# Two recurrent products of a GRU stage written as halves of 64 columns

## The chip, the cores and the metric

The kernel runs on one core of a Trainium2 chip. Its time is the device time of one execution in microseconds (us); of several runs the median is taken. The engines are TensorE (PE, with its weight loads shown apart as PEld), VectorE (DVE), ScalarE (ACT), GpSimd (POOL) and SyncE (SP).

## What is computed

A chain of four residual layers on x, of shape 2 x 2048 x 512 (2 batch rows, 2048 steps, 512 features), in float32:

```python
x = x + leaky(x)      # L0: h = tanh(h*leak + sigmoid(h @ Wh.T + z_t @ Wz.T + b) * z_t), step by step
x = x + mixture(x)    # L1: mixture of 16 experts, tokens routed by their ids, no recurrence
x = x + gru(x)        # L2, step by step:
    z = sigmoid(xzt + h @ U_z + vz)
    r = sigmoid(xrt + h @ U_r + vr)
    hh = tanh(xht + (r * h) @ U + vh)
    h = (1.0 - z) * h + z * hh
x = x + adapted(x)    # L3: one 512 x 512 layer for each batch row
```

The GRU takes its 2048 steps one after the other, and within a step the candidate hh needs r, which needs the state h of the step before.

## The kernel before

The 2048 steps are cut into four spans of 512. While the GRU works on one span, the leaky recurrence already works on the next, so that there are five stages: the leaky recurrence alone (512 steps), three stages in which both run side by side (1536 steps, called the combined stages here), and the GRU alone (512 steps), which also computes early output rows of L3. Between the stages stands the mixture of experts. `recurrences` writes one stage; all its instructions for TensorE, VectorE and ScalarE are written out in program order, step by step, and each engine takes its own in that order, held only by semaphores.

The gates are R, Z, H (GRU) and L (leaky). A product of a state with a 512 x 512 matrix is `matvec`: the state of 2 rows x 512 features is the stationary operand, the matrix streams. The 512 output columns are cut into four groups of 128, which go to four column tiles of the array (32 columns each, so PSUM partitions 0, 32, 64, 96); with four chunks of the contraction that makes 16 matmuls of 128 columns. The profile lists two MATMUL and two LDWEIGHTS for each, so 32 and 32 in one product. Steps go in blocks of 16 that share a PSUM region: at step s of a block the stationary operand holds the states of the steps 0 to s of it (2(s+1) columns), so that the new sums fall on rows 2s and 2s+1. Before, `bank[g][p]` gave each gate two banks, one for either block parity p, and used 128 of 512 columns. ScalarE writes the constants into the region (`begin`, L582), TensorE adds the products of the inputs for the next block (`project`, L127, 4 matmuls for each step), and `matvec` adds the recurrent ones.

A step then runs so: TensorE makes R and Z; VectorE transposes the R region from PSUM to SBUF in 32 x 32 blocks (L706); ScalarE takes the sigmoid (L594); VectorE multiplies r by h (L708, `rh`); TensorE makes H (L539); VectorE transposes Z (L710) and, after ScalarE's sigmoid (L596), computes (1-z)h (L718, `kept`); VectorE transposes H (L723), ScalarE takes tanh (L603), and one VectorE scan writes the new h (L725), on which R of the next step waits. In the combined stages L and its own chain (L713, L731, L606, L733, L611) and the projection (L552) come in between; on TensorE the order is R, Z, H, L, projection.

Of the kernel before, what the change touches and what calls it, by code (L numbers as in the profile page):

```python
# [12 lines left out]
B = 2  # L13
# [13 lines left out]
NI = SPAN // U  # L27
R, Z, H, L = range(4)
E = 16
F = 1024  # L30
# [93 lines left out]
def project(pe, bank, w, x, q):  # L124

    for j in range(NG):
        last = pe.matmul(bank[32 * j:32 * j + B * G, 0:P], x[:, q, :], w[:, q, j * P:(j + 1) * P],  # L127
                         start=False, stop=(q == KC - 1), tile_position=(0, 32 * j), skip_group_check=True)
    return last

# [274 lines left out]
def recurrences(nc, k, dram, leaky, gru, out=None):  # L405
# [3 lines left out]


    with_l, with_g = leaky is not None, gru is not None
    tag = k.next_run()
    with ExitStack() as ctx:
# [8 lines left out]
        gates = with_g * [R, Z, H] + with_l * [L]  # L422
        bank = [[k.banks[2 * g], k.banks[2 * g + 1]] for g in range(4)]
        const_in = [sem(f"const_in{g}") if g in gates else None for g in range(4)]
# [80 lines left out]
        def _(pe):  # L505
# [11 lines left out]
            for g in gates:  # L517
                if g in (R, L):
                    pe.wait_ge(xp_g_in if g == R else xp_l_in, 1)
                pe.wait_ge(const_in[g], 1)  # L520
                for q in range(KC):
                    project(pe, bank[g][0], w_in[g], inputs(g, 0), q)

            for i in range(NI):
                for u in range(U):
                    st = i * U + u
                    p, s = u // G, u % G

                    if with_g:
                        pe.wait_ge(g_h, st + 1)  # L530
                        matvec(pe, bank[R][p], k.ug[:, R], second(k.h_gru[:])[:, :, state_window(u)]).then_inc(r_ps, 1)
                        matvec(pe, bank[Z][p], k.ug[:, Z], second(k.h_gru[:])[:, :, state_window(u)]).then_inc(z_ps, 1)
                    elif with_l:
                        pe.wait_ge(l_h, st + 1)
                        matvec(pe, bank[L][p], k.wh, k.h_leaky[:, :, state_window(u)]).then_inc(l_ps, 1)

                    if with_g:
                        pe.wait_ge(rh_ready, st + 1)
                        matvec(pe, bank[H][p], k.ug[:, H], rh[:, :, 0:B * (s + 1)]).then_inc(h_ps, 1)  # L539
                    if with_l and with_g:  # L540
                        pe.wait_ge(l_h, st + 1)
                        matvec(pe, bank[L][p], k.wh, k.h_leaky[:, :, state_window(u)]).then_inc(l_ps, 1)

                    g, q = s // KC, s % KC
                    if g in gates:
                        if s == 0:
                            pe.wait_ge(xp_g_in, i * 2 + p + 2)
                        if s == L * KC:
                            pe.wait_ge(xp_l_in, i * 2 + p + 2)
                        if q == 0:  # L550
                            pe.wait_ge(const_in[g], i * 2 + p + 2)
                        project(pe, bank[g][1 - p], w_in[g], inputs(g, 1 - p), q)  # L552

# [23 lines left out]
        def _(act):  # L577
# [8 lines left out]
            if with_g:  # L586
                begin(R, 1)
            for i in range(NI):
                for u in range(U):
                    st = i * U + u  # L590
                    p, s = u // G, u % G
                    if with_g:
                        act.wait_ge(pre_r, st + 1)
# [3 lines left out]
                    if s % KC == KC - 1:  # L597
                        g = (s + 1) // KC % 4
                        if g in gates:
                            begin(g, p if s == G - 1 else 1 - p)  # L600
                    if with_g:
                        act.wait_ge(pre_h, st + 1)
                        act.activation(first(add_g[:]), turned(th, s), ACT.Tanh).then_inc(cand, 1)  # L603
                    if with_l:
                        act.wait_ge(l_pre, st + 1)
                        act.activation(first(add_l[:]), turned(tl, s), ACT.Sigmoid).then_inc(l_gate, 1)  # L606
                        act.wait_ge(l_summed, st + 1)
                        if s == 0:

                            act.wait_ge(l_added, i * 2 + p + 1)  # L610
                        act.activation(at(k.h_leaky, u + 1), second(up[:]), ACT.Tanh).then_inc(l_h, 1)  # L611

        @block.gpsimd
        def _(pool):
# [32 lines left out]
            with pool.Fori(0, NI) as i:  # L647
                for p in range(2):
                    begun = i * U + p * G + 1

                    if with_g:
                        wait_alone(k, pool, r_ps, begun)
                        stage(xp_g[:, p], gru, i, p + 2).then_inc(xp_g_in, 1)
# [12 lines left out]
        def _(dve):  # L666
# [30 lines left out]
            for i in range(NI):  # L697
                for u in range(U):
# [4 lines left out]
                    if with_g:  # L703
                        h = second(pairs_at(k.h_gru, before))
                        dve.wait_ge(r_ps, st + 1)
                        dve.transpose(tr[:], bank[R][p][:, 0:P]).then_inc(pre_r, 1)  # L706
                        dve.wait_ge(r_gate, st + 1)
                        dve.tensor_tensor(at(rh, s), gr[:], h, ALU.mult).then_inc(rh_ready, 1)  # L708
                        dve.wait_ge(z_ps, st + 1)
                        dve.transpose(tz[:], bank[Z][p][:, 0:P]).then_inc(pre_z, 1)  # L710
                    if with_l:
                        dve.wait_ge(l_h, st + 1)
                        dve.tensor_tensor(second(add_l[:]), at(k.h_leaky, before), leak[:], ALU.mult).then_inc(l_leaked, 1)  # L713
                    if with_g:
# [3 lines left out]
                        dve.scalar_tensor_tensor(second(add_g[:]), second(times_g[:]), 1.0, h, ALU.subtract, ALU.mult, reverse0=True).then_inc(g_kept, 1)  # L718
                        dve.wait_ge(h_ps, st + 1)
                        dve.wait_ge(g_kept, st + 1)  # L720
                        if s == 0:
                            dve.wait_ge(g_added, i * 2 + p + 1)
                        dve.transpose(th[:], bank[H][p][:, 0:P]).then_inc(pre_h, 1)  # L723
                        dve.wait_ge(cand, st + 1)
                        dve.tensor_tensor_scan(pairs_at(k.h_gru, u + 1), times_g[:], add_g[:], 0.0, ALU.mult, ALU.add).then_inc(g_h, 1)  # L725
                    if with_l:
                        dve.wait_ge(l_ps, st + 1)
                        dve.wait_ge(l_leaked, st + 1)
                        if s == 0:
                            dve.wait_ge(x_ring_in, i * 2 + p + 2)  # L730
                        dve.transpose(tl[:], bank[L][p][:, 0:P]).then_inc(l_pre, 1)  # L731
                        dve.wait_ge(l_gate, st + 1)
# [507 lines left out]
```

## Time and profile before

| | |
|---|---|
| median of 3 runs | 10977.12 us (10973.88 to 10981.73) |
| the profiled execution | 10955.1 us |
| its span, first to last instruction | 10953.3 us |
| TensorE busy | 93% of the span |
| VectorE busy | 43% |
| steps that make R, Z and H | 2048, of which 1536 with L |

Busy time of TensorE counts a matmul from its start to its modelled end, some 0.27 us, while the next ones already stream; its share says little about how full the array is. The pace at which matmuls start does, and the waits that end in front of each product.

### The profile page before, as it was taken

To read this page: it belongs to the slowest core of one execution; us is meant where nothing else is said; L and a number is where in the kernel's file an instruction comes from. 1 tells how busy PE (TensorE), PEld (TensorE's weight loads), DVE (VectorE), ACT (ScalarE), POOL (GpSimd) and SP (SyncE) were. 2 spreads that over 40 slices of the span, in tenths; PEclk is the share of its full clock that TensorE was granted. 3 is DMA by queue.
4 is the path that set the end of the run, shared out by engine and by line. 5 is a ranking of instruction groups with operands and counts; after the bars stand their busy time and mean duration, and the time that the engine had idled before them with its cause. 6 is when DMAs were issued, how large, how long until landed. Compare 5 with 4: busy or idle time off the path is not lost. (4 is left out here: it accounts for less than half of the span.)

```text
span 10953.3 us, 611383 instructions
## 1 busy us (share of the span) xinstructions
PE 10183.5 (93%) x285198; PEld 8180.6 (75%) x285199; DVE 4736.8 (43%) x19229; ACT 2403.9 (22%) x10971; POOL 313.0 (3%) x739
## 2 busy tenths in 40 slices
PE   6777889999999889999999889999999889999999
PEld 4444449999999559999999469999998457777776
DVE  3333225555555335555555235555555233333333
ACT  1111102222222112222222012222222011111111
POOL 0000000000000000000000000000000000000000
PEclk9999999999999999999999999999999999999999
DMA  2000350000000430000000520000000510000000
GB/s 87 33 33 25 137 198 5 5 5 5 5 5 5 178 151 5 5 5 5 5 5 5 219 109 5 5 5 5 5 5 38 234 65 6 6 6 8 6 6 13
DMA packets 67491, 453.32 MB, mean 41 GB/s; under 512 B 8833, under 2 KB 8833, under 8 KB 39778
## 3 DMA queue, kind: packets, MB, share of 16 engines
q1 hardware_dynamic: 50658, 381.17, 8.9%
q8 instruction: 2213, 36.26, 1.4%
q10 hardware_dynamic: 9216, 16.78, 0.4%
q0 software_dynamic: 5120, 16.78, 0.4%
q14 instruction: 284, 2.33, 0.1%
HBM read 364.30 MB, written 50.40 MB: 38 GB/s over the span
## 5 line engine op out<-in xcount | busy, mean ns | idle before, releaser
L119 PE MATMUL bank<-weights,h_gru 128*2 128x128 f32 x131072 | 4014.2, 274 | 116.1 <-DVE h_gru L725 115.9
L119 PEld LDWEIGHTS bank<-weights,h_gru 128*2 128x2 f32 x131072 | 3453.4, 111 | 417.5 <-DVE h_gru L725 270.2
L119 PE MATMUL bank<-weights,h_leaky 128*2 128x128 f32 (+1 forms) x65536 | 2172.2, 273 | 229.5 <-ACT h_leaky L611 229.5
L119 PE MATMUL bank<-weights,rh_run 128*2 128x128 f32 (+1 forms) x65536 | 2189.0, 274 | 34.5 <-DVE rh_run L708 13.5
L119 PEld LDWEIGHTS bank<-weights,h_leaky 128*2 128x2 f32 (+1 forms) x65536 | 1753.5, 97 | 522.7 <-ACT h_leaky L611 516.0
L119 PEld LDWEIGHTS bank<-weights,rh_run 128*2 128x2 f32 (+1 forms) x65536 | 1607.9, 97 | 586.2 <-DVE rh_run L708 579.1
L706 DVE STREAM_TRANSPOSE r_t_run<-bank 128x128 f32<-128x128 f32 x2048 | 649.2, 317 | 1166.1 <-PE bank L119 1166.1
L723 DVE STREAM_TRANSPOSE h_t_run<-bank 128x128 f32<-128x128 f32 x2048 | 649.2, 317 | 632.1 <-PE bank L119 631.2
L731 DVE STREAM_TRANSPOSE l_t_run<-bank 128x128 f32<-128x128 f32 x2048 | 648.9, 317 | 632.5 <-PE bank L119 508.2
L606 ACT ACTIVATE l_gate_and_h_run<-l_t_run 128x8 f32<-128x8 f32 x2048 | 444.4, 217 | 1793.2 <-DVE l_t_run L731 1793.2
L603 ACT ACTIVATE cand_and_keep_run<-h_t_run 128x8 f32<-128x8 f32 x2048 | 442.9, 216 | 1695.6 <-DVE h_t_run L723 1695.6
L594 ACT ACTIVATE gate_r_run<-r_t_run 128x8 f32<-128x8 f32 x2048 | 429.2, 210 | 1598.1 <-DVE r_t_run L706 1598.1
L710 DVE STREAM_TRANSPOSE z_t_run<-bank 128x128 f32<-128x128 f32 x2048 | 648.7, 317 | 225.4 <-PE bank L119 5.7
L596 ACT ACTIVATE zero_and_z_run<-z_t_run 128x8 f32<-128x8 f32 x2048 | 444.6, 217 | 1366.6 <-DVE z_t_run L710 1366.6
L733 DVE TENSOR_TENSOR_SCAN l_update_run<-l_x_ring_run,l_gate_and_h_run 128x16 f32<-128x16 f32 x2048 | 393.8, 192 | 579.2 <-ACT l_gate_and_h_run L606 579.2
L725 DVE TENSOR_TENSOR_SCAN h_gru<-zero_and_z_run,cand_and_keep_run 128x16 f32<-128x16 f32 x2048 | 393.2, 192 | 577.5 <-ACT cand_and_keep_run L603 577.5
L127 PE MATMUL bank<-weights,g_x_proj_run 128*32 128x128 f32 x12672 | 633.5, 274 | 2.2 <-ACT bank L582 2.2
L708 DVE TENSOR_TENSOR rh_run<-gate_r_run,h_gru 128x8 f32<-128x8 f32 x2048 | 361.2, 176 | 564.0 <-ACT gate_r_run L594 564.0
L718 DVE SCALAR_TENSOR_TENSOR cand_and_keep_run<-zero_and_z_run,h_gru 128x8 f32<-128x8 f32 x2048 | 356.8, 174 | 470.4 <-ACT zero_and_z_run L596 466.1
L611 ACT ACTIVATE h_leaky<-l_update_run 128x8 f32<-128x8 f32 x2048 | 436.0, 213 | 528.7 <-DVE l_update_run L733 528.7
L898 PE MATMUL bank<-weights,xt_run 128*128 128x512 f32 x1024 | 465.4, 608 | 68.8 <-DVE xt_run L941 68.8
L910 PE MATMUL bank<-weights,hidden_run 128*128 128x512 f32 x1024 | 456.6, 599 | 0.0
(159 smaller groups left out, 4128.4 us busy)
## 6 DMA issues: line engine op xcount, KB each, us to landing
weights<-in_w_key SPq DMA_DIRECT2D x64, 2048.0 KB, 8.4
weights<-in_w_value SPq DMA_DIRECT2D x64, 2048.0 KB, 13.1
ada_w_run<-in_w SPq DMA_DIRECT2D x16, 1024.0 KB
xin_run<-expert_in SPq DMA_DIRECT2D x64, 256.0 KB, 13.1
expert_out<-yo_run ACTq DMA_DIRECT2D x64, 256.0 KB, 10.3
weights<-in_wg SPq DMA_DIRECT2D x12, 1024.0 KB, 15.1
weights<-in_ug SPq DMA_DIRECT2D x12, 1024.0 KB, 22.2
acts<-in_x SPq DMA_DIRECT2D x8, 1024.0 KB, 20.2
```

The source lines that it names most:

```text
L119: last = pe.matmul(bank[32 * j:32 * j + m, 0:P], states[:, q, :], w[:, q, j * P:(j + 1) * P], start=False, stop=(q == KC - 1), tile_positi ...
L127: last = pe.matmul(bank[32 * j:32 * j + B * G, 0:P], x[:, q, :], w[:, q, j * P:(j + 1) * P], start=False, stop=(q == KC - 1), tile_positio ...
L596: act.activation(second(times_g[:]), turned(tz, s), ACT.Sigmoid).then_inc(z_gate, 1)
L603: act.activation(first(add_g[:]), turned(th, s), ACT.Tanh).then_inc(cand, 1)
L606: act.activation(first(add_l[:]), turned(tl, s), ACT.Sigmoid).then_inc(l_gate, 1)
L611: act.activation(at(k.h_leaky, u + 1), second(up[:]), ACT.Tanh).then_inc(l_h, 1)
L706: dve.transpose(tr[:], bank[R][p][:, 0:P]).then_inc(pre_r, 1)
L710: dve.transpose(tz[:], bank[Z][p][:, 0:P]).then_inc(pre_z, 1)
L723: dve.transpose(th[:], bank[H][p][:, 0:P]).then_inc(pre_h, 1)
L731: dve.transpose(tl[:], bank[L][p][:, 0:P]).then_inc(l_pre, 1)
L898: last = pe.matmul(k.banks[1 + h][:, :], xt[:, o, :], key[s][:, o, h * 512:(h + 1) * 512], start=(o == 0), stop=(o == KC - 1))
L910: last = pe.matmul(k.banks[5][:, :], hid[:, f, :], val[s][:, f, :], start=(f == 0), stop=(f == FC - 1))
```

## The change

R and H get two banks each, and in each a half of the columns: `parts(g, p)` gives the regions of a gate for block parity p with the first column of each. Bank 0 holds columns 0 to 63 of each R group of 128 and bank 1 columns 64 to 127, for both parities side by side; H has banks 2 and 3 in the same way, Z keeps whole regions but has both parities in bank 4, L stays in banks 6 and 7. `matvec` runs once for each part, so R and H are 32 matmuls of 64 columns (first all 16 of one half, then the other 16), and each half raises its own semaphore count. VectorE transposes the halves in two instructions of 128 x 64. `project` and `begin` write halves too. Because two parities now share a bank, the order and the waits change so that no engine touches a bank while TensorE writes it: TensorE waits for the constants ahead of R at step 0 and ahead of Z at step 4 of a block; the projection for Z waits for Z's transpose; the projection for H (steps 8 to 11 of a block) moves from behind L to between Z and H; ScalarE's `begin` for H (step 7) moves behind the tanh.

```diff
-def matvec(pe, bank, w, states):
+def matvec(pe, out, w, states, first):
-    m = states.shape[2]
+    m, n = states.shape[2], out.shape[1]
     for q in range(KC):
         for j in range(NG):
-            last = pe.matmul(bank[32 * j:32 * j + m, 0:P], states[:, q, :], w[:, q, j * P:(j + 1) * P],
+            last = pe.matmul(out[32 * j:32 * j + m], states[:, q, :], w[:, q, j * P + first:j * P + first + n],
...
+        def parts(g, p):
+            if g in (R, H):
+                return [(k.banks[g + n][:, p * HALF:(p + 1) * HALF], n * HALF) for n in range(2)]
+            if g == Z:
+                return [(k.banks[4][:, p * P:(p + 1) * P], 0)]
+            return [(k.banks[6 + p][:, 0:P], 0)]
...
                     if with_g:
+                        h = second(k.h_gru[:])[:, :, state_window(u)]
                         pe.wait_ge(g_h, st + 1)
-                        matvec(pe, bank[R][p], k.ug[:, R], second(k.h_gru[:])[:, :, state_window(u)]).then_inc(r_ps, 1)
+                        if s == R * KC:
+                            pe.wait_ge(const_in[R], i * 2 + p + 2)
+                        for out, first_column in parts(R, p):
+                            matvec(pe, out, k.ug[:, R], h, first_column).then_inc(r_ps, 1)
...
+                        if s // KC == H:
+                            project_next(i, s, p)
+                        pe.wait_ge(rh_ready, st + 1)
+                        for out, first_column in parts(H, p):
+                            matvec(pe, out, k.ug[:, H], rh[:, :, 0:B * (s + 1)], first_column).then_inc(h_ps, 1)
...
+                    if s // KC != H and s // KC in gates:
+                        project_next(i, s, p)
...
             def begin(g, p):
-                act.activation(bank[g][p][:, 0:P], k.bias[:, g, :], ACT.Copy).then_inc(const_in[g], 1)
+                for out, first_column in parts(g, p):
+                    last = act.activation(out, k.bias[:, g, first_column:first_column + out.shape[1]], ACT.Copy)
+                last.then_inc(const_in[g], 1)
...
-                        dve.wait_ge(r_ps, st + 1)
-                        dve.transpose(tr[:], bank[R][p][:, 0:P]).then_inc(pre_r, 1)
+                        for n, (sums, first_column) in enumerate(parts(R, p)):
+                            dve.wait_ge(r_ps, 2 * st + 1 + n)
+                            dve.transpose(tr[:, first_column:first_column + HALF], sums).then_inc(pre_r, 1)
```

On TensorE, step 8 of a block (18 columns of states; `h_gru` is the state h, `rh_run5` the product r*h, `g_x_proj_run5` the inputs to project) stood so before:

```order
L119 MATMUL bank0<-weights,h_gru 18x128 [waits g_h_run5]
L119 MATMUL bank0<-weights,h_gru 18x128 x15
L119 MATMUL bank2<-weights,h_gru 18x128 x16
L119 MATMUL bank4<-weights,rh_run5 18x128 [waits g_rh_ready_run5]
L119 MATMUL bank4<-weights,rh_run5 18x128 x15
L119 MATMUL bank6<-weights,h_leaky 18x128 [waits l_h_run5]
L119 MATMUL bank6<-weights,h_leaky 18x128 x15
L127 MATMUL bank5<-weights,g_x_proj_run5 32x128 [waits const_in2_run5]
L127 MATMUL bank5<-weights,g_x_proj_run5 32x128 x3
```

The same step stands so in the changed kernel:

```order
L121 MATMUL bank0<-weights,h_gru 18x64 [waits g_h_run5]
L121 MATMUL bank0<-weights,h_gru 18x64 x15
L121 MATMUL bank1<-weights,h_gru 18x64 x16
L121 MATMUL bank4<-weights,h_gru 18x128 x16
L131 MATMUL bank2<-weights,g_x_proj_run5 32x64 [waits const_in2_run5]
L131 MATMUL bank2<-weights,g_x_proj_run5 32x64 x3
L131 MATMUL bank3<-weights,g_x_proj_run5 32x64 x4
L121 MATMUL bank2<-weights,rh_run5 18x64 [waits g_rh_ready_run5]
L121 MATMUL bank2<-weights,rh_run5 18x64 x15
L121 MATMUL bank3<-weights,rh_run5 18x64 x16
L121 MATMUL bank6<-weights,h_leaky 18x128 [waits l_h_run5]
L121 MATMUL bank6<-weights,h_leaky 18x128 x15
```

R and H are twice as many matmuls of half the columns, and the projection for H has moved ahead of the wait for r*h; at the other twelve steps of a block the projection stays last.

On VectorE one step of a combined stage (`l_` names belong to the leaky recurrence) was this before:

```order
L706 STREAM_TRANSPOSE r_t_run<-bank 128x128 [waits g_r_ps_run5]
L708 TENSOR_TENSOR rh_run<-gate_r_run,h_gru 128x4x2 [waits g_r_gate_run5]
L710 STREAM_TRANSPOSE z_t_run<-bank 128x128 [waits g_z_ps_run5]
L713 TENSOR_TENSOR l_gate_and_h_run<-h_leaky,leak_run 128x4x2 [waits l_h_run5]
L718 SCALAR_TENSOR_TENSOR cand_and_keep_run<-zero_and_z_run,h_gru 128x4x2 [waits g_z_gate_run5]
L723 STREAM_TRANSPOSE h_t_run<-bank 128x128 [waits g_kept_run5,g_h_ps_run5]
L725 SCALAR_TENSOR_TENSOR h_gru<-zero_and_z_run,cand_and_keep_run 128x16 [waits g_cand_run5]
```

It is this in the changed kernel:

```order
L733 STREAM_TRANSPOSE r_t_run<-bank 128x64 [waits g_r_ps_run5] x2
L735 TENSOR_TENSOR rh_run<-gate_r_run,h_gru 128x4x2 [waits g_r_gate_run5]
L737 STREAM_TRANSPOSE z_t_run<-bank 128x128 [waits g_z_ps_run5]
L740 TENSOR_TENSOR l_gate_and_h_run<-h_leaky,leak_run 128x4x2 [waits l_h_run5]
L745 SCALAR_TENSOR_TENSOR cand_and_keep_run<-zero_and_z_run,h_gru 128x4x2 [waits g_z_gate_run5]
L752 STREAM_TRANSPOSE h_t_run<-bank 128x64 [waits g_kept_run5,g_h_ps_run5]
L752 STREAM_TRANSPOSE h_t_run<-bank 128x64 [waits g_h_ps_run5]
L754 SCALAR_TENSOR_TENSOR h_gru<-zero_and_z_run,cand_and_keep_run 128x16 [waits g_cand_run5]
```

Nothing changes places on VectorE, but both transposes have become two, and the first half of H stands behind `kept` (L745) as the whole transpose did.

## Rows read from the trace of the kernel before

**Rows 1.** A combined and a GRU-only stretch: from:to, length, busy us (count) by engine, clock.

```profile
2000.00:3000.00 1000.00, 995.02 (x34352) 901.75 (x34350) 520.63 (x2273) 281.57 (x1326) 29.06 (x80) 1.00 0.02 5
...
9800.00:10800.00 1000.00, 940.16 (x26342) 744.97 (x26346) 386.12 (x1550) 170.37 (x807) 12.71 (x32) 1.00 0.02 7
```

**Rows 2.** Waits in the combined stretch, 2000 to 3000: us in total, times, longest.

```profile
PEld bank L119 <- DVE rh_run L708: 72.1, 251, 0.6
...
PEld bank L119 <- DVE h_gru L725: 0.5, 2, 0.2
```

**Rows 3.** The same waits in the GRU-only stretch, 9800 to 10800.

```profile
PEld bank L119 <- DVE h_gru L725: 133.0, 254, 0.7
...
PEld bank L119 <- DVE rh_run L708: 70.4, 253, 0.3
```

**Rows 4.** One combined step in order of time: start us, length us, engine, line, what.

```profile
2015.68 1.97 PE L119 MATMUL bank<-weights,h_gru 128*22 128x128 f32 x64
...
2016.31 0.19 DVE L733 TENSOR_TENSOR_SCAN l_update_run<-l_x_ring_run,l_gate_and_h_run 128x16 f32<-128x16 f32 x1 [0.28 <-ACT l_gate_and_h_run L606]
...
2016.84 0.32 DVE L706 STREAM_TRANSPOSE r_t_run<-bank 128x128 f32<-128x128 f32 x1 [0.34 <-PE bank L119]
...
2017.43 0.17 DVE L708 TENSOR_TENSOR rh_run<-gate_r_run,h_gru 128x8 f32<-128x8 f32 x1 [0.28 <-ACT gate_r_run L594]
2017.65 0.80 PEld L119 LDWEIGHTS bank<-weights,rh_run 128*22 128x22 f32 x32 [0.27 <-DVE rh_run L708]
...
2017.71 0.32 DVE L710 STREAM_TRANSPOSE z_t_run<-bank 128x128 f32<-128x128 f32 x1
2017.95 0.13 DVE L713 TENSOR_TENSOR l_gate_and_h_run<-h_leaky,leak_run 128x8 f32<-128x8 f32 x1
...
2018.31 0.18 DVE L718 SCALAR_TENSOR_TENSOR cand_and_keep_run<-zero_and_z_run,h_gru 128x8 f32<-128x8 f32 x1 [0.23 <-ACT zero_and_z_run L596]
...
2018.55 1.06 PE L119 MATMUL bank<-weights,h_leaky 128*22 128x128 f32 x32
2018.80 0.32 DVE L723 STREAM_TRANSPOSE h_t_run<-bank 128x128 f32<-128x128 f32 x1 [0.31 <-PE bank L119]
2019.15 0.22 ACT L603 ACTIVATE cand_and_keep_run<-h_t_run 128x8 f32<-128x8 f32 x1 [0.87 <-DVE h_t_run L723]
...
2019.40 0.19 DVE L725 TENSOR_TENSOR_SCAN h_gru<-zero_and_z_run,cand_and_keep_run 128x16 f32<-128x16 f32 x1 [0.28 <-ACT cand_and_keep_run L603]
...
2019.64 0.44 PE L119 MATMUL bank<-weights,h_gru 128*24 128x128 f32 x8
```

**Rows 5.** R's start in another step: matmuls begun within 0.1 and 0.2 us.

```profile
3001.71 0.30 PE L119 MATMUL bank<-weights,h_gru 128*8 128x128 f32 x4
...
3001.71 0.41 PE L119 MATMUL bank<-weights,h_gru 128*8 128x128 f32 x8
```

**Rows 6.** R and Z together, with 8 and with 32 columns of states.

```profile
3001.71 1.94 PE L119 MATMUL bank<-weights,h_gru 128*8 128x128 f32 x64
...
2035.55 1.99 PE L119 MATMUL bank<-weights,h_gru 128*32 128x128 f32 x64
```

**Rows 7.** Weight loads by columns, combined stretch: count, busy us, mean ns of one.

```profile
L119 PEld LDWEIGHTS bank<-weights,h_gru 128*32 128x32 f32 x1024 | 27.9, 140 | 1.4
...
L119 PEld LDWEIGHTS bank<-weights,h_gru 128*2 128x2 f32 x1024 | 25.5, 85 | 2.1
```

**Rows 8.** Groups of all the trace: count, busy us, mean ns of one.

```profile
L119 PE MATMUL bank<-weights,h_gru 128*2 128x128 f32 x131072 | 4014.2, 274 | 116.1 <-DVE h_gru L725 115.9
...
L723 DVE STREAM_TRANSPOSE h_t_run<-bank 128x128 f32<-128x128 f32 x2048 | 649.2, 317 | 632.1 <-PE bank L119 631.2
...
L217 DVE TENSOR_TENSOR gate_const<-bank,gate_const 128x128 f32<-128x128 f32 x3 | 0.9, 292 | 3.9 <-PE bank L249 3.9
...
L214 DVE TENSOR_TENSOR hidden_pre<-bank,ln_gb 128x4 f32<-128x4 f32 x2 | 0.3, 162 | 6.9 <-PE bank L232 6.9
...
L582 ACT ACTIVATE bank<-gate_const 128x128 f32<-128x128 f32 x532 | 140.9, 267 | 249.9 <-PE bank L510 249.9
```

More of the change, by code:

```diff
@@ L28 @@
 R, Z, H, L = range(4)
+HALF = P // 2
 E = 16
@@ L110, in state_window, with project @@
     return slice(B * first, B * (first + s + 1))
-def matvec(pe, bank, w, states):
-    m = states.shape[2]
+def matvec(pe, out, w, states, first):
+    m, n = states.shape[2], out.shape[1]
     for q in range(KC):
         for j in range(NG):
-            last = pe.matmul(bank[32 * j:32 * j + m, 0:P], states[:, q, :], w[:, q, j * P:(j + 1) * P],
+            last = pe.matmul(out[32 * j:32 * j + m], states[:, q, :], w[:, q, j * P + first:j * P + first + n],
                              start=False, stop=(q == KC - 1), tile_position=(0, 32 * j), skip_group_check=True)
     return last
[L124 to L129, printed above, removed]
+def project(pe, parts, w, x, q):
+    for out, first in parts:
+        n = out.shape[1]
+        for j in range(NG):
+            pe.matmul(out[32 * j:32 * j + B * G], x[:, q, :], w[:, q, j * P + first:j * P + first + n],
+                      start=False, stop=(q == KC - 1), tile_position=(0, 32 * j), skip_group_check=True)
 def chunk_steps(a, c):
@@ L537, in _ @@
[L537 to L552, printed above, removed]
+                        if s == R * KC:
+                            pe.wait_ge(const_in[R], i * 2 + p + 2)
@@ new lines, in _ @@
+                        for out, first_column in parts(R, p):
+                            matvec(pe, out, k.ug[:, R], h, first_column).then_inc(r_ps, 1)
+                        if s == Z * KC:
+                            pe.wait_ge(const_in[Z], i * 2 + p + 2)
+                        for out, first_column in parts(Z, p):
+                            matvec(pe, out, k.ug[:, Z], h, first_column).then_inc(z_ps, 1)
+                        if s // KC == H:
+                            project_next(i, s, p)
@@ new lines, in _ @@
+                        pe.wait_ge(rh_ready, st + 1)
+                        for out, first_column in parts(H, p):
+                            matvec(pe, out, k.ug[:, H], rh[:, :, 0:B * (s + 1)], first_column).then_inc(h_ps, 1)
+                    if with_l:
+                        pe.wait_ge(l_h, st + 1)
+                        for out, first_column in parts(L, p):
+                            matvec(pe, out, k.wh, k.h_leaky[:, :, state_window(u)], first_column).then_inc(l_ps, 1)
+                    if s // KC != H and s // KC in gates:
+                        project_next(i, s, p)
@@ L651, in _ @@
                     if with_g:
-                        wait_alone(k, pool, r_ps, begun)
+                        wait_alone(k, pool, r_ps, (i * U + p * G) * 2 + 1)
                         stage(xp_g[:, p], gru, i, p + 2).then_inc(xp_g_in, 1)
@@ L709, in _ @@
                         dve.wait_ge(z_ps, st + 1)
-                        dve.transpose(tz[:], bank[Z][p][:, 0:P]).then_inc(pre_z, 1)
+                        dve.transpose(tz[:], parts(Z, p)[0][0]).then_inc(pre_z, 1)
                     if with_l:
@@ L718, in _ @@
                         dve.scalar_tensor_tensor(second(add_g[:]), second(times_g[:]), 1.0, h, ALU.subtract, ALU.mult, reverse0=True).then_inc(g_kept, 1)
[L719 to L723, printed above, removed]
+                        for n, (sums, first_column) in enumerate(parts(H, p)):
+                            dve.wait_ge(h_ps, 2 * st + 1 + n)
+                            if n == 0:
+                                dve.wait_ge(g_kept, st + 1)
+                            if n == 0 and s == 0:
+                                dve.wait_ge(g_added, i * 2 + p + 1)
+                            dve.transpose(th[:, first_column:first_column + HALF], sums).then_inc(pre_h, 1)
                         dve.wait_ge(cand, st + 1)
@@ L730, in _ @@
                             dve.wait_ge(x_ring_in, i * 2 + p + 2)
-                        dve.transpose(tl[:], bank[L][p][:, 0:P]).then_inc(l_pre, 1)
+                        dve.transpose(tl[:], parts(L, p)[0][0]).then_inc(l_pre, 1)
                         dve.wait_ge(l_gate, st + 1)
```

36 lines of the change are left out of this document (22 added, 14 removed).

## The prediction

> **What bounds the kernel now.** I read a combined and a GRU-only stretch by engine first, then what TensorE waits for in each, then one step in order of time. In both stretches the waits number 251 to 254 in 1000 us [rows 2, 3], so a step takes about 3.95 us with L in it or without. A step that is no shorter without a quarter of its matmuls is not bound by the count of matmuls but by the chain through its four engines. [Rows 4] give that chain, counted from R's start (2015.68): R's transpose starts at 1.16, r*h at 1.75, H at 1.97, H's transpose at 3.12, the scan at 3.72, the next R at 3.96. Each link starts 0.03 to 0.07 us after the one before it ends.
>
> TensorE is nearly as long. Four matmuls, one for each column tile, start within some 0.02 us, and the next four 0.11 us later [rows 5]; call four a wave. L's 32 last 1.06 us [rows 4], one lasts 0.274 [rows 8], so eight waves are (1.06 - 0.274 - 0.02) / 7 = 0.109 us apart. At the granted clock of 1.00, 2.4 GHz [rows 1], that is 262 cycles: two for each of 128 columns, and 6 more. R and Z are 16 waves and 0.04 of first loads, 1.78; H starts at 1.97, so TensorE idles 0.19 ahead of H (the 72.1 / 251 = 0.29 that its loads wait [rows 2], less the 0.1 that they run ahead). From there H, L and the projection are 18 waves, 1.96, and end at 3.95, just when the next h is there: ahead of R there were 2 waits in 251 steps [rows 2]. In the GRU-only stage R waits 133.0 / 254 = 0.52 us [rows 3]. **So in the combined stages only time cut ahead of H counts; in the GRU-only stage time cut anywhere in the chain counts.**
>
> **The change part by part.** *Matmuls of 64 columns.* No row shows one. Two cycles a column and the same 6 cycles make a wave of 134 cycles, 0.0558 us. Bounds: 0.0545, half of a wave of now, and 0.109, a wave that does not shrink. I take 0.0558, since the two cycles a column are what the engine does, and the 6 stand at each wave's start. R or H then takes 16 x 0.0558 = 0.893 against 8 x 0.109 = 0.872: 0.02 us more each. Its last wave starts 0.07 later and is 0.05 shorter, so the last sum also comes 0.02 later. The price of an error is high: 32 waves in each of 2048 steps, 66 us for each ns.
>
> *Twice as many weight loads.* They hide now: R and Z take 1.94 us with 8 columns of states and 1.99 with 32 [rows 6], and the 0.05 is the first load alone. From 2 to 32 columns a load of h grows by 140 - 85 = 55 ns [rows 7], 1.8 ns a column, so that one of 32 takes some 0.059 us of its tile, just over a wave of 0.0558. Only the last step of each block of 16 feels that: 16 x 0.003 = 0.05 us in 128 steps, 6 us.
>
> *The transposes.* One of 128 columns takes 317 ns [rows 8]. VectorE's other reads of PSUM take 162 ns for 4 columns and 292 for 128 [rows 8], 1.05 ns a column, so half a transpose is 317 - 64 x 1.05 = 250 ns. Bounds: 160, with no fixed part, and 317; I take 250, as the slope comes from the same engine and the same memory. After the second half is there, 0.067 less remains. R's first half is there at about 0.41 + 0.22 + 0.07 + 0.04 = 0.74 (seven waves with the stagger of four, one half-length matmul, the hand-off, the first load). VectorE is free of the scan of L at 2016.31 + 0.19 [rows 4], which is 0.82; so the first half runs from 0.82 to 1.07, and the second can start at 1.18. Its extra instruction is hidden. H starts 0.067 - 0.02 = 0.046 us earlier.
>
> H's first half must wait for `kept`, which ended at 2.81 [rows 4] and ends 0.02 later since Z does. So it starts at about 2.88, and the second half's sums come at 3.12 - 0.046 + 0.02 = 3.09. VectorE started the small operation behind Z's transpose 0.24 us after it, though that transpose takes 0.317 [rows 4]: the next one starts 0.077 before the end. The first half thus holds it until 2.88 + 0.17 = 3.05. It fits, with 0.04 us to spare. The second half then ends at 3.34 instead of 3.44.
>
> *The projection for H.* In 4 of 16 steps its 0.22 us move into the idle time ahead of H. Z ends at 1.80, so H starts at 2.02, 0.05 later than now, without its first load's 0.02; with the 0.02 for H and 0.067 less transpose the next R comes some 0.02 us earlier. The projection is then missing behind L, where TensorE would wait for h instead.
>
> *The rest costs nothing while its cover holds.* ScalarE writes halves: two operations of at most 267 ns [rows 8] in place of one. For R and Z they stand ahead of tanh, for which ScalarE waits 0.8 us, from the start of `kept` to the end of H's transpose. For H they stand behind tanh and ahead of L's sigmoid; tanh ends at 2019.37, and L's matmuls at 2018.55 + 1.06 = 2019.61 with a transpose still to follow [rows 4], so some 0.5 us cover them; without that cover L's chain would come some 0.3 us later in one step of 16. The new waits of TensorE (constants, Z's transpose) hold everything queued behind them, R or the projection and then R, but they are for things done over half a step before.
>
> *The sum.* Combined, 12 steps of 16 (1152 steps): 0.046 less ahead of H, 0.02 more in H, 0.026 less; -30 us. Combined with the moved projection (384): -0.02 each, -8. GRU-only, 12 of 16 (384): next R 0.09 earlier by the chain, of which I take 0.08 as VectorE is tight there, -31. GRU-only with the moved projection (128): -3. With the 6 us for the loads: **-66 us**. The 512 leaky steps and the mixture are as before. The profiled execution took 10955.1, so this makes 10889; the median of the runs is 22 us higher, and it is the median that I forecast: 10977 - 66 = **10911 us**, 0.6% less.
>
> **The rivals.** *A wave of 64 columns has more overhead than one of 128 has* (the other side of the line). Place: each of the 32 waves of R and H. If the rest is 12 cycles and not 6, 2.4 ns more, then 2.4 x 66 = +157, and -66 becomes +91: 11068 us. It decides from 1 ns on. For it: four tiles start one after another over 0.02 us [rows 5], which is a fifth of a wave now and would be a third. Against it: the rest was 6 cycles with 8 and with 32 columns of states alike [rows 6].
>
> *The wave does not shrink.* Loads and matmuls go out one by one, and never faster than now in any row: 8 in 0.109 us, 13.6 ns each. If that is the rate at which they are issued and not the streaming, R and H take 1.74 us each. A combined step gains 0.066 of idle time and loses 1.74: +1.68; a GRU-only step saves 0.13 by both transposes and loses 1.74: +1.61. In sum 1536 x 1.68 + 512 x 1.61 = +3400, 14380 us. It decides when an issue takes over 7 ns. Against it: four starts lie within 0.02 us [rows 5], 7 ns for a load and its matmul; for it: those may have been waiting in the queue. The Trainium skill (TensorE: Matmul & The Clock Gate, Back-to-back issue gap) speaks for it: a matmul of up to 64 columns takes some 60 cycles, about 25 ns, from start to start, however few its columns. By it four would take 0.1 us, and halves would save nothing. The trace agrees only if that floor is one for the engine; as [rows 5] have starts on different tiles 7 ns apart, it can be one for each tile, and 134 cycles lie above it.
>
> *VectorE does not overlap two transposes of PSUM.* Then H's first half runs from 2.88 to 3.13 and 0.03 of hand-off follows, or later if the wait for `kept` takes up to 0.07 [rows 4]; the second half ends at up to 3.46, not before 3.44. A step gets up to 0.02 longer in both stages, 2048 x 0.02 = +41: up to 11018 us. Against it is the 0.24 of [rows 4], which was measured with another operation behind.
>
> That the halves do not overlap at all would need VectorE to wait for both; its order has each half behind its own count.
>
> **How the numbers follow.** Forecast and its neighbours below it 58%; longer waves 18%; waves that do not shrink 14%; VectorE 10%. 0.2%, 22 us, is about what a measurement can tell from no change. Faster: the forecast's 58%, and 2% of the rivals at their mild end, 60%. Within 0.2%: part of the longer waves (0.7 to 1.3 ns) and half of VectorE's, 14%. Slower: the 14% and 12% of the others, 26%. Low end: waves of 0.0545, 1.3 x 66 = 86 less, 10825. High end: longer waves, 11068. Below and above are left the waves that do not shrink and 6% of the rest.
>
> **What would show it.** The start of R: four matmuls 0.056 us apart, and R's and Z's 96 in about 2.0 us; waves of 0.058 or 0.109 would prove the first or the second rival. The transposes of 128 x 64: 250 ns, the two of H 0.17 us or more apart. Waits ahead of H in the combined stretch: from 0.29 to about 0.22 us a step. Waits ahead of R there: new in the four steps of a block with the moved projection, none in the others. The GRU-only stage: steps of 3.87 us, and 3.93 with the moved projection. The forecast is wrong if the combined steps do not shorten while TensorE's idle time does: then the halves gave back on TensorE what they freed.

## The result, and the profile after

| | before | after |
|---|---|---|
| median of 4 runs each, in turns on one chip | 10979.42 us | 14397.83 us |
| range | 10973.88 to 10981.77 | 14384.93 to 14431.73 |
| ratio | | 1.312, 95% interval 1.310 to 1.314 |
| span of the profiled execution | 10953.3 us | 14383.1 us |

The change makes the kernel 31% slower: +3418 us where -66 was forecast. The time lies in both kinds of step. From one sigmoid of R to the next, a combined step takes 5.85 us on average where it took 3.96, and a GRU-only step 4.96 where it took 3.95: 1536 x 1.89 + 512 x 1.01 = 3420 us, all of it.

The first lines to compare are the count of instructions and the queue that brings them. The page of before has:

```profile
span 10953.3 us, 611383 instructions
...
q8 instruction: 2213, 36.26, 1.4%
```

and the page of after, with the groups that answer to [rows 8]:

```profile
span 14383.1 us, 895155 instructions
...
PE 10872.1 (76%) x424718; PEld 8707.2 (61%) x424719; DVE 5274.6 (37%) x23325; ACT 2428.7 (17%) x11239; POOL 312.7 (2%) x739
...
q8 instruction: 3304, 54.13, 1.6%
...
L121 PE MATMUL bank<-weights,h_gru 128*2 128x64 f32 x196608 | 4575.7, 240 | 1398.5 <-issue 1282.0
...
L121 PE MATMUL bank<-weights,rh_run 128*2 128x64 f32 x131072 | 2557.0, 220 | 986.1 <-issue 984.6
...
L733 DVE STREAM_TRANSPOSE r_t_run<-bank 128x64 f32<-128x64 f32 x4096 | 998.8, 245 | 2038.0 <-PE bank L121 2032.5
L752 DVE STREAM_TRANSPOSE h_t_run<-bank 128x64 f32<-128x64 f32 x4096 | 937.3, 244 | 1407.9 <-PE bank L121 1245.1
```

The columns of q8 are packets, MB, and share of the DMA engines' time. 54.13 MB in 3304 packets are 16 KB each; 424718 matmuls and 424719 loads in 3304 packets are 257 each. So q8 brings TensorE's instructions, in blocks of 256, and 128 matmuls with their loads make a block. Ahead of R's, Z's and H's matmuls stand some 2270 us of idle time that ends in `issue`, which is idle time for which the profile shows no wait. In [rows 8] R and Z had 116 us of idle time, nearly all for h.

The same stretch as [rows 1], 2000 to 3000 us, after the change (columns as there), and a GRU-only stretch:

```profile
2000.00:3000.00 1000.00, 736.95 (x35050) 654.23 (x35051) 396.50 (x1891) 193.66 (x925) 19.91 (x55) 1.00 0.02 5
12800.00:13800.00 1000.00, 812.36 (x34750) 660.46 (x34742) 373.69 (x1642) 138.66 (x671) 10.27 (x26) 0.99 0.02 7
```

The granted clock is 1.00 and 0.99, as good as before, and the matmuls begun in 1000 us are 35050 against 34352: TensorE gets through the same number of instructions in a microsecond as before, with more of them to a step. The DMA view of 2000 to 3000 us has, before:

```profile
q8 instruction: 268, 4.39, 1.8%
```

and after, in the combined stretch:

```profile
q8 instruction: 274, 4.49, 1.8%
```

That is a block each 3.73 us before and each 3.65 us after. The waits of TensorE in the same stretch of after (us in total, times, longest), matmuls first and then weight loads:

```profile
PE bank L121 <- issue: 250.6, 260, 1.6
```

```profile
PEld bank L121 <- issue: 300.7, 259, 1.8
PEld bank L121 <- DVE rh_run L735: 17.7, 91, 0.2
PEld bank L131 <- issue: 15.6, 15, 1.4
PEld bank L121 <- DVE h_gru L754: 7.5, 33, 0.2
```

The loads stop for `issue` 259 + 15 = 274 times, once for each of the 274 blocks, 1.15 us each time. In [rows 2] there was no such line at all. One of these stops in order of time:

```profile
2603.25 1.08 PEld L121 LDWEIGHTS bank<-weights,h_gru 128*28 128x28 f32 x67
2603.25 1.33 PE L121 MATMUL bank<-weights,h_gru 128*28 128x64 f32 x66
...
2604.05 0.23 DVE L733 STREAM_TRANSPOSE r_t_run<-bank 128x64 f32<-128x64 f32 x1
...
2604.46 0.25 DVE L733 STREAM_TRANSPOSE r_t_run<-bank 128x64 f32<-128x64 f32 x1 [0.18 <-PE bank L121]
...
2605.26 0.38 PE L121 MATMUL bank<-weights,h_gru 128*28 128x128 f32 x5 [0.68 <-issue]
2605.26 0.24 PEld L121 LDWEIGHTS bank<-weights,h_gru 128*28 128x28 f32 x8 [0.93 <-issue]
```

R's two halves and the first matmuls of Z go out fast, 66 matmuls and 67 loads within 1.33 - 0.22 = 1.1 us (0.22 is the length of the last), some 8 ns each; the first half is transposed beside the second. Then, in the middle of Z, a weight load of the same operands waits 0.93 us for nothing that another engine does.

The times of the single packets in this trace show what the stops follow. In the stretch 2000 to 3000 us TensorE pauses 273 times for more than 0.6 us, and from one pause to the next it starts 256 instructions (255 or 256 in nine cases of ten). It goes on 1.39 us after a packet of q8 has landed (the middle half: 1.34 to 1.43 us), and the next packet starts 1.19 us after that and takes 1.07 us, in the mean. Together that is the 3.65 us of a block; no packet of q8 is under way in the 1.39 us for which TensorE still stands.

### The profile page after: what moved, and what is told of

It is laid out like the page before. It is cut to its first block and busy times, and to the rows that moved or that the text cites. A ratio compares the mean times of both kernels' runs of the same rounds, so it can differ in the third digit from the quotient of the medians.

```text
span 14383.1 us, 895155 instructions
## 1 busy us (share of the span) xinstructions
PE 10872.1 (76%) x424718; PEld 8707.2 (61%) x424719; DVE 5274.6 (37%) x23325; ACT 2428.7 (17%) x11239; POOL 312.7 (2%) x739
## 3 DMA queue, kind: packets, MB, share of 16 engines
q8 instruction: 3304, 54.13, 1.6%
## 5 line engine op out<-in xcount | busy, mean ns | idle before, releaser
L121 PE MATMUL bank<-weights,h_gru 128*2 128x64 f32 x196608 | 4575.7, 240 | 1398.5 <-issue 1282.0
L121 PEld LDWEIGHTS bank<-weights,h_gru 128*2 128x2 f32 x196608 | 3785.8, 112 | 1917.4 <-issue 1564.7
L121 PE MATMUL bank<-weights,rh_run 128*2 128x64 f32 x131072 | 2557.0, 220 | 986.1 <-issue 984.6
L121 PEld LDWEIGHTS bank<-weights,rh_run 128*2 128x2 f32 x131072 | 2084.9, 97 | 1376.0 <-issue 1145.6
L121 PE MATMUL bank<-weights,h_leaky 128*2 128x128 f32 (+1 forms) x65536 | 2397.8, 273 | 567.1 <-issue 337.2
L733 DVE STREAM_TRANSPOSE r_t_run<-bank 128x64 f32<-128x64 f32 x4096 | 998.8, 245 | 2038.0 <-PE bank L121 2032.5
L752 DVE STREAM_TRANSPOSE h_t_run<-bank 128x64 f32<-128x64 f32 x4096 | 937.3, 244 | 1407.9 <-PE bank L121 1245.1
L131 PE MATMUL bank<-weights,g_x_proj_run 128*32 128x64 f32 (+1 forms) x21120 | 809.8, 231 | 144.5 <-issue 140.4
L131 PEld LDWEIGHTS bank<-weights,g_x_proj_run 128*32 128x32 f32 x21120 | 619.5, 111 | 178.5 <-issue 178.0
L745 DVE SCALAR_TENSOR_TENSOR cand_and_keep_run<-zero_and_z_run,h_gru 128x8 f32<-128x8 f32 x2048 | 356.6, 174 | 476.5 <-ACT zero_and_z_run L622 474.3
```

Of the source, the lines that this page charges most:

```text
L121: last = pe.matmul(out[32 * j:32 * j + m], states[:, q, :], w[:, q, j * P + first:j * P + first + n], start=False, stop=(q == KC - 1), til ...
L131: pe.matmul(out[32 * j:32 * j + B * G], x[:, q, :], w[:, q, j * P + first:j * P + first + n], start=False, stop=(q == KC - 1), tile_positi ...
L733: dve.transpose(tr[:, first_column:first_column + HALF], sums).then_inc(pre_r, 1)
L752: dve.transpose(th[:, first_column:first_column + HALF], sums).then_inc(pre_h, 1)
```

## The experiments

Theory A, formed from this trace: TensorE cannot get more than a block of 256 instructions each 3.67 us or so (the mean of the two stretches of after), whatever is in them, so a step takes at least its instructions / 256 x 3.67 us.

**R and H in one part again**, with both block parities in one bank, and the order and the waits of the changed kernel:

```diff
-            if g in (R, H):
+            if g in HALVED:                     # HALVED = ()
                 return [(k.banks[g + n][:, p * HALF:(p + 1) * HALF], n * HALF) for n in range(2)]
-            if g == Z:
-                return [(k.banks[4][:, p * P:(p + 1) * P], 0)]
+            if g != L:
+                return [(k.banks[4 if g == Z else g][:, p * P:(p + 1) * P], 0)]
```

> The changed kernel with its banks, its order and its waits, but R and H each written in one part of 128 columns again: as many TensorE instructions as before (272 in a combined step, 204 in a GRU-only step). Theory A, the supply of instructions: TensorE's stream arrives in blocks of 256 instructions, one each 3.67 us or so at best, and only the number of instructions makes the changed kernel slow. Then this one is back at the time of before: 10960 to 11000 us, combined and GRU-only steps of 3.95 us. Theory B, the new waits and shared banks make TensorE slow: 14000 us or more stay. Theory C, a wave of 64 columns on the array lasts as long as one of 128: same as A here.

Measured: 10981.96 us, 1.0012 of before (1.0003 to 1.0022). That is 10 us, which counts as the same time, so shared banks, order and waits cost next to nothing; theory B falls. The whole loss comes with the halves.

**Only R, or only H, in halves** (`HALVED = (R,)` and `HALVED = (H,)`):

> Only R in halves, H in one part: 64 TensorE instructions more per step than before, and on average 4 more for the projection: 340 in a combined step, 272 in a GRU-only step. Theory A (a block of 256 instructions each 3.67 us): combined steps of 340/256 x 3.67 = 4.87 us, GRU-only steps free of it, since 272/256 x 3.67 = 3.90 is under their 3.95. In sum 1536 x 0.92 = +1410: 12390 us, 12300 to 12500. Theory C (waves of 64 columns do not shrink): 0.84 more in a combined step and 0.8 more in a GRU-only step, +1700: 12680 us, and the GRU-only steps take 4.75 us.

> Only H in halves, R in one part: as many instructions as with only R in halves. Theory A: combined steps of 4.87 us, GRU-only steps of 3.90 to 3.97, in sum 12390 us, 12300 to 12500. Theory C: 12680 us, GRU-only steps of 4.75 us.

Measured: 12404.8 us, 1.1305 (1.1283 to 1.1328), and 12398.5 us, 1.1299 (1.1277 to 1.1322), where A said 12390. Combined steps average 4.85 and 4.87 us (A: 4.87), GRU-only steps 4.05 and 4.01 (A: 3.90 to 3.97; C: 4.75). C does not fit the GRU-only steps: a halved product costs them hardly anything, because they have no L and so have room for it. They come out a little longer than A said. They too are near the limit, at 276 loads and matmuls to a step and 267 and 269 blocks in 1000 us; that this is the reason is not tested by itself.

**The kernel before with unused matmuls of 2 columns** in the GRU-only steps, 16 and 32 products of them:

```diff
+                        for f in range(4):                  # 8 in the second
+                            for j in range(NG):
+                                pe.matmul(bank[R][1 - p][32 * j:32 * j + 2, 256:258], k.ug[:, R, f % KC, 0:2], k.ug[:, R, f % KC, j * P:j * P + 2],
+                                          start=False, stop=True, tile_position=(0, 32 * j), skip_group_check=True)
```

> The kernel before, with 16 unused products of 2 columns (64 TensorE instructions) more in each GRU-only step, in the 0.52 us in which R waits there for h: 268 instructions in such a step. Theory A: 268/256 x 3.67 = 3.84 us, under the 3.95 us of the chain: 0 to +30 us, 10980 to 11010. Theory D (each load or matmul takes 13.6 ns of the engine's issue, whatever the blocks): 64 x 0.0136 = 0.87 us in a gap of 0.52, so +0.35 x 512 = +180 us, 11160. Theory C (array time): waves of 2 columns are short, or at most as long as those of 128, 8 x 0.109 = 0.87 us, as in D.

> The kernel before, with 32 unused products of 2 columns (128 TensorE instructions) more in each GRU-only step, in R's 0.52 us of waiting: 332 instructions in such a step. Theory A (a block of 256 TensorE instructions each 3.67 us at best): 332/256 x 3.67 = 4.76 us, +0.81 x 512 = +415 us: 11390, with an idle time of TensorE put down to issue once in 128 matmuls. Theory D (13.6 ns of issue for each load or matmul): 1.74 us in 0.52, +1.22 x 512 = +625: 11600. Theory E (only array time counts, and 2 columns take next to none): no change, 10980.

Measured: 10986.99 us, 1.0012 (1.0002 to 1.0022), and 11438.23 us, 1.0422 (1.0401 to 1.0443), where A said 10980 to 11010 and 11390. D (11160, 11600) misses both, and E the second. 64 more instructions to a step are nearly free and the next 64 cost 0.9 us, though there is next to nothing in them to stream. That is a limit on the number of instructions, and it is there without any halves. The GRU-only stretch 9800 to 10800 of the second, by engine (columns as in [rows 1]) and TensorE's first wait in it:

```profile
9800.00:10800.00 1000.00, 903.20 (x34668) 726.23 (x34664) 314.21 (x1264) 139.04 (x658) 10.30 (x26) 1.00 0.03 7
```

```profile
PE bank L119 <- issue: 78.3, 140, 1.2
```

[Rows 1] had 26342 matmuls there, and before, the matmuls and loads of L119 had no wait for `issue` in this stretch; only the loads of the early output rows had short ones, of 0.2 us.

**The changed kernel with half of L**, once half of its columns and once half of its chunks:

```diff
-                            matvec(pe, out, k.wh, k.h_leaky[:, :, state_window(u)], first_column).then_inc(l_ps, 1)
+                            matvec(pe, out[:, 0:HALF] if with_g else out, k.wh, ...).then_inc(l_ps, 1)
...
+                            matvec(pe, out, k.wh, ..., first_column, 2 if with_g else KC).then_inc(l_ps, 1)
```

> The changed kernel, but L's products in the stages with a GRU stream only 64 of 128 columns (half of L's sums are left out): as many instructions, some 0.43 us less of array time in each combined step. Theory A (a block of 256 TensorE instructions each 3.67 us at best): no change, 14300 to 14450 us. Theory C (array time, waves of 64 as long as those of 128): waves of L would not shrink either, no change. Theory F (TensorE is bound by the columns that it streams and by overhead of the halves): -0.43 x 1536 = -660, 13740.

> The changed kernel, but L's products in the stages with a GRU take only 2 of their 4 chunks (half of L's contraction is left out): the same streamed columns as with half of L's columns, but 32 instructions less, 376 in a combined step. Theory A: 376/256 x 3.67 = 5.39 us a combined step, -0.46 x 1536 = -705: 13690, 13600 to 13800. Theory C: -0.43 x 1536 = -660 as well. Only the pair of the two kernels with half of L's columns or chunks decides: equal gains speak for F, a gain with the chunks alone for A or C.

Measured: 14338.29 us and 13652.58 us, 1.308 (1.306 to 1.311) and 1.246 (1.243 to 1.248) of before, where the changed kernel has 1.312. Half of the streaming is worth nearly nothing as long as the instructions stay; taking 32 of 408 instructions away is worth 0.47 us of a combined step (5.85 to 5.38), A's 0.46. F falls.

These stretches of 1000 us side by side, steps counted by ScalarE's waits ahead of tanh, loads and matmuls by the engine view, blocks by the DMA view:

| kernel, stretch | steps | loads and matmuls to a step | blocks |
|---|---|---|---|
| before, combined | 252 | 273 | 268 |
| before, GRU-only | 253 | 208 | 206 |
| before with 16 small, GRU-only | 252 | 272 | 267 |
| before with 32 small, GRU-only | 206 | 337 | 271 |
| only R in halves, combined | 206 | 340 | 274 |
| only H in halves, combined | 207 | 340 | 275 |
| after with half of L's chunks, combined | 185 | 378 | 273 |
| after with half of L's columns, combined | 172 | 406 | 273 |
| after, combined | 172 | 408 | 274 |
| after, GRU-only | 202 | 344 | 272 |

From 337 instructions to a step on, the blocks stand at 271 to 275 in every kernel, 3.64 to 3.69 us each, and the steps give way.

**Do the halves pay where instructions are few?** The kernels before and after with R and H at 2 of 4 chunks, Z and L at 1, in the stages with a GRU:

```diff
-                        matvec(pe, bank[R][p], k.ug[:, R], second(k.h_gru[:])[:, :, state_window(u)]).then_inc(r_ps, 1)
+                        matvec(pe, bank[R][p], k.ug[:, R], second(k.h_gru[:])[:, :, state_window(u)], 2).then_inc(r_ps, 1)
```

(Z, H and L in the same way, and the halves of after too.)

> The kernel before with a part of the contraction left out: in the stages with a GRU, R and H take 2 of 4 chunks, Z 1 and L 1: 112 instructions in a combined step, which no supply of instructions can bound. The chain loses 4 of 8 waves of 0.109 us in R and 4 in H: steps of 3.95 - 0.87 = 3.08 us, 10975 - 2048 x 0.87 = 9190 us. It is the base for the next kernel.

> The changed kernel with the same part of the contraction left out: R and H take 2 of 4 chunks, Z 1 and L 1 in the stages with a GRU: 184 instructions in a combined step, 184/256 x 3.67 = 2.64 us, so the blocks do not bound it. If the halves do on the chain what the prediction said (transposes of 250 ns, the first of them beside the second half's matmuls), its steps are 0.05 to 0.09 us shorter than those of the kernel before with the same parts left out, -100 to -185 us against it. If VectorE does not overlap, or waves of 64 columns do not shrink (then +0.87 a step), it is not shorter.

Measured: 9237.96 us whole, 9306.55 us in halves: the halves lose 69 us, where 100 to 185 less was expected. One step shows why, as H is too short here. The whole one:

```profile
2005.62 0.62 PE L119 MATMUL bank<-weights,rh_run 128*8 128x128 f32 x16 [0.67 <-DVE rh_run L708]
...
2006.07 0.18 DVE L718 SCALAR_TENSOR_TENSOR cand_and_keep_run<-zero_and_z_run,h_gru 128x8 f32<-128x8 f32 x1 [0.23 <-ACT zero_and_z_run L596]
...
2006.35 0.32 DVE L723 STREAM_TRANSPOSE h_t_run<-bank 128x128 f32<-128x128 f32 x1
```

and the halves:

```profile
2005.75 0.63 PE L121 MATMUL bank<-weights,rh_run 128*4 128x64 f32 x32 [0.60 <-DVE rh_run L735]
...
2006.20 0.17 DVE L745 SCALAR_TENSOR_TENSOR cand_and_keep_run<-zero_and_z_run,h_gru 128x8 f32<-128x8 f32 x1 [0.23 <-ACT zero_and_z_run L622]
...
2006.48 0.38 DVE L752 STREAM_TRANSPOSE h_t_run<-bank 128x64 f32<-128x64 f32 x2
```

H's matmuls are over about when `kept` ends (2006.24 against 2006.25 in the whole one, 2006.38 against 2006.37 in halves), so both halves wait for it and then take 0.38 us one after the other, where the whole took 0.32. So H loses the 0.06 that R gains. That leaves the median step 0.01 us longer; the rest of the 69 us, which are 0.03 us a step, lies in the longer steps, and no run takes it apart. In the full kernel H's sums come after `kept` [rows 4], so this pair says nothing of H there.

**The same with a full H**: H at all 4 chunks, R at 2, Z and L at 1, and no projection, so that the instructions still fit:

```diff
-                        matvec(pe, bank[H][p], k.ug[:, H], rh[:, :, 0:B * (s + 1)], 2).then_inc(h_ps, 1)
+                        matvec(pe, bank[H][p], k.ug[:, H], rh[:, :, 0:B * (s + 1)]).then_inc(h_ps, 1)
...
+                        if not with_g:
                             project(pe, bank[g][1 - p], w_in[g], inputs(g, 1 - p), q)
```

> The kernel before, with R at 2 of 4 chunks, Z and L at 1, H at all 4 and no projection of the inputs in the stages with a GRU (these parts of the products are left out): 144 instructions in a combined step. Four waves of 0.109 us less on the chain: 2048 x 0.436 less than 10965, 10070 us; steps of 3.51 us. H's sums now come after kept, as in the full kernel. It is the base for the next kernel.

> The changed kernel with the same parts left out: 224 instructions in a combined step, 3.21 us at 3.67 us a block, so the blocks do not bound it. Theory G, the halves do on the chain what the prediction said: each of R and H comes out 0.04 to 0.07 us earlier, steps of 3.37 to 3.43 us, 150 to 290 us less than the base. Theory H, as the kernels with 2 chunks in H suggested: only R's halves gain (0.07), and H's lose as much, because VectorE cannot start the first early: the time of the base within 50 us. Theory I, blocks are felt already above some 200 instructions in such a step: slower than the base, with issue idle once in 128 matmuls.

Measured: 10084.43 us whole, 10038.22 us in halves, 46 us less, where G said 150 to 290, H the same time within 50, I a loss. (The whole one has 128 loads and matmuls to a combined step; the 144 above still counts the projection.) By the total alone H would stand, but the total hides two answers. In the GRU-only stretch 8500 to 9500 the whole has

```profile
ACT cand_and_keep_run L604 <- DVE h_t_run L724: 294.2, 285, 1.1
```

and the halves have

```profile
ACT cand_and_keep_run L628 <- DVE h_t_run L753: 291.8, 292, 1.3
```

that is 1000 / 285 = 3.51 and 1000 / 292 = 3.42 us a step, 0.08 to 0.09 less, the prediction's 0.08. Both products have a share in it: from the new h to r*h the median step takes 1.31 us instead of 1.36, and from there to the next h 2.10 instead of 2.15. So in this stage theory H falls and G holds. H and its transpose in one step, whole:

```profile
2600.32 1.07 PE L119 MATMUL bank<-weights,rh_run 128*24 128x128 f32 x32 [0.66 <-DVE rh_run L709]
...
2601.47 0.32 DVE L724 STREAM_TRANSPOSE h_t_run<-bank 128x128 f32<-128x128 f32 x1 [0.51 <-PE bank L119]
2601.82 0.21 ACT L604 ACTIVATE cand_and_keep_run<-h_t_run 128x8 f32<-128x8 f32 x1 [0.90 <-DVE h_t_run L724]
```

and in halves:

```profile
2600.03 1.09 PE L121 MATMUL bank<-weights,rh_run 128*20 128x64 f32 x64 [0.60 <-DVE rh_run L736]
...
2600.76 0.25 DVE L753 STREAM_TRANSPOSE h_t_run<-bank 128x64 f32<-128x64 f32 x1
...
2601.18 0.25 DVE L753 STREAM_TRANSPOSE h_t_run<-bank 128x64 f32<-128x64 f32 x1 [0.18 <-PE bank L121]
2601.47 0.22 ACT L628 ACTIVATE cand_and_keep_run<-h_t_run 128x8 f32<-128x8 f32 x1 [1.02 <-DVE h_t_run L753]
```

H takes 1.09 us in 64 matmuls where it took 1.07 in 32 (these are the medians of the stage too), so waves of 64 columns do shrink to half, and theory C falls. The first half is transposed beside the second, and tanh starts 1.44 us after H's start, not 1.50. In the combined stretch 2000 to 3000 nothing of this is left in the mean, 281 steps against 283, though the median step is shorter there too, 3.49 us against 3.53. There the weight loads of the halves have

```profile
PEld bank L121 <- issue: 135.3, 146, 1.3
```

where the whole has

```profile
PEld bank L119 <- issue: 72.8, 70, 1.1
```

Most of these are not stops of the kind above. All 70 of the whole kernel, and 124 of the 146, are waits for h or r*h like the others, in which the load starts 0.12 us after the result is there instead of 0.05; the profile only fails to name what they waited for, and they cost 0.06 us each. The 70 stand in one step of four, which keeps the waits of the projection that was taken out. The other 22 stand in the midst of a product, 1.2 to 1.7 us after a packet of q8 has landed, as the stops of the changed kernel do. One of them, in H:

```profile
2209.45 1.08 PE L121 MATMUL bank<-weights,rh_run 128*28 128x64 f32 x60 [0.59 <-DVE rh_run L736]
...
2211.58 0.25 PE L121 MATMUL bank<-weights,rh_run 128*28 128x64 f32 x2 [1.04 <-issue]
```

Pauses of this kind of 0.3 us or more come to 17 us in the 1000, or 0.06 us a step, about what the halves gain. So blocks cost time there at 247 in 1000 us already, below the 276 that is the most seen. Theory I has the kind of loss right for that stage, but not its extent: there are 22 stops in 247 blocks, and the kernel as a whole is not slower than its base.

No run is faster than the kernel before with all its work. In the full kernel R or H alone in halves makes the GRU-only steps 276 instructions, and they got longer by 0.06 to 0.10 us.

## Why the prediction was wrong

The sign, the size and the range missed.

- **What bounds the kernel now.** "A step that is no shorter without a quarter of its matmuls is not bound by the count of matmuls" was true of the kernel before, but it says nothing of how far away that bound is. It was 2% away: [rows 1] have 34352 + 34350 instructions in 1000 us, which are 268 blocks, and no run got more than 276. The q8 line of the page was there to be read too.
- **Twice as many weight loads: the step that failed.** The prediction put 6 us on them, since they hide on the array beside the matmuls. They do, but a load and a matmul are also instructions. 272 become 408 in a combined step and 204 become 340 in a GRU-only step, 5.85 and 4.87 us at 3.67 us a block. With R and H in one part nothing is left of the loss, so this term makes up all of the measured +3418 us, and it was not in the sum. It was a mistake to price two operations for their busy time and none for their number.
- **The rival "the wave does not shrink"** has the time, 14380 against 14398, and was given 14%. It was right that the loads and matmuls are bound by their number, and wrong in how: 13.6 ns was the mean pace of before, and not a least one. Inside a block they go out at some 8 ns each and the waves do shrink; then the engine stands still until the next block. That it has the time is luck: it asks +1.68 us of a combined step and +1.61 of a GRU-only step, which measured +1.89 and +1.01, and over 1536 and 512 steps the two errors, some 320 us less and 310 more, cancel. The four starts within 0.02 us [rows 5] spoke against an issue rate, as the prediction said, but not against a limit over a longer stretch, and that was not thought of.
- **Matmuls of 64 columns** were right: 0.02 us more for H, as the 1.09 and 1.07 show. The rival of longer waves, at 2.4 ns more each, would have added 0.04 us to that; it falls.
- **The transposes of halves**: 245 and 244 ns for the forecast 250. Two of them in a row take 0.38 us, less than two times 0.245, so VectorE does overlap them and the third rival falls.
- **The chain**: 0.08 to 0.09 us less in a GRU-only step, with R at half its chunks, for the forecast 0.08. It is shown only where instructions are few; in the changed kernel it is buried. What was forecast for the combined steps with all their work is shown by no run.
- **The first half's wait for `kept`** was tight, as the prediction said. With short H it cost what R's halves gained; with full H it did not.
- **The rest** (waits, banks, the moved projection) was put at nothing to some us of gain; with R and H in one part it measured 10 us of loss, which counts as the same time.

The Trainium skill (Runtime: NRT & Kernel Launch, Instruction fetch mechanics) says that instructions come in blocks of 16 KiB, 256 instructions each, that the next is fetched while one is executed, and that this is hidden, because an engine issues more slowly than they arrive. The size of the blocks agrees with the q8 lines, and the fetch during execution with the packets of after, each of which starts after TensorE has gone on, 1.19 us in the mean. That the fetch is hidden agrees with the combined stretch of before, which has no `issue` waits at 268 blocks in 1000 us, and not with that of after, which stops 274 times in 274 blocks; there the measurement decides.

## What to carry to other kernels

Count an engine's instructions per unit of time, and not only their durations, before splitting an operation: in this kernel each matmul brings its own load, and 256 of both took at least some 3.65 us, 14.3 ns each. Compare the packets of the instruction queue in a busy stretch with that; a kernel of small matmuls can be a few per cent from it while no wait of the profile names it. Look at where an `issue` stands, too: one in front of a product can be an ordinary wait that the profile does not name, one in the midst of a product cannot. When such idle time comes as often as the instruction queue has packets, fewer and larger instructions are what helps; shorter ones are not.

## What the runs showed of the hardware

- Over six kernels and two stages that ask for more, q8 brings 271 to 276 blocks of 16 KB in 1000 us, 4.4 to 4.5 GB/s. Its packets fill 1.8% of 16 engines' 1000 us, that is 288 us for 274 packets, 1.05 us each, though one comes each 3.65 us. In the changed kernel the other 2.6 us are 1.39 us from the landing to the first instruction of the block and 1.19 us from there to the start of the next packet, in the mean, so that one packet at a time is under way. Why these two take so long is not shown by these runs, nor whether other traffic or another layout of the program would change them.
- Single stops appear before that limit: 22 in 1000 us at 247 blocks in the combined steps of the last kernel. That uneven demand brings them is likely but not shown.
- A transpose of 128 x 64 takes 245 ns and one of 128 x 128 takes 317, so two halves one after the other cost 0.38 us or more against 0.32. They pay only if the first lies beside the product.
